# Attention and ternary layer on eight cores: the first batch's q split in halves, k's placements reordered, the second batch's values moved

## The diff under test

GpSimd makes the q split of the first batch in halves of 256 columns, with a wait for each half. k's low part is placed by ScalarE ahead of the raw copy and not behind it. The two placements of k's middle part of stage 0 go from GpSimd to SyncE. The values of the second batch are computed behind the first scores, into bank 4, and are copied by ScalarE, no longer by VectorE. Four light matmuls are dropped. On ScalarE the middle part of q goes ahead of the copy of the first weight product.

```diff
-PLACED_BY_SP, PLACED_BY_ACT, PLACED_BY_POOL = 6, 1, 5
+PLACED_BY_SP, PLACED_BY_ACT, PLACED_BY_POOL = 8, 1, 3
+VALUES_AT = -9
-        values_banks = [banks[:, 2 + b, :] for b in range(BATCH)]
+        values_banks = [banks[:, 2, :], banks[:, RING, :]]
 # SyncE
             place(sp, 1, Q_SIDE, HIGH, gather_done[1])
             place(sp, 0, K_SIDE, HIGH, gather_done[0])
+            place(sp, 0, K_SIDE, MIDDLE, gather_done[0])
             place(sp, 1, K_SIDE, HIGH, gather_done[1])
 # TensorE, next_bank and scores
                 if n == 0:
+                    pe.wait_ge(v_read[1], 1)
+                elif n == 1:
                     pe.wait_ge(raw_read, 4)
...
                 elif step:
-                    pe.wait_ge(v_read, BATCH)
+                    pe.wait_ge(qk_read, 4 * PIECES[0])
+                    pe.wait_ge(v_read[0], 1)
 # TensorE, ahead of the loop
             values(0)
-            light(PAUSE, 0)
+            light(PAUSE - 1, 0)
             raw_projection(0)
-            light(PAUSE, 0)
+            light(1, 0)
             join_weights(2)
             raw_projection(1)
-            pe.wait_ge(qk_read, 4 * PIECES[0])
-            values(1)
-            light(2, 0)
+            light(1, 0)
 # TensorE, in the loop, behind scores and weighted_values
+                if at == VALUES_AT:
+                    pe.wait_ge(raw_read, 1)
+                    values(1)
 # ScalarE
             high(0, Q_SIDE)
+            middle(0, Q_SIDE)
             round_read(0)
-            middle(0, Q_SIDE)
             high(0, K_SIDE)
             middle(0, K_SIDE)
             round_read(1)
-            raw_copy(0)
             act.wait_ge(fills, 4)
             place(act, 0, K_SIDE, LOW, placed_by_act)
+            raw_copy(0)
...
+                if at == VALUES_AT:
+                    act.wait_ge(v_full, 2)
+                    act.copy(v_nat[:, 1, :, :], values_banks[1].rearrange("p (t d) -> p t d", d=D)).then_inc(v_read[1], 1)
 # VectorE
-            for b in range(BATCH):
-                dve.wait_ge(v_full, b + 1)
-                dve.tensor_copy(v_nat[:, b, :, :], values_banks[b].rearrange("p (t d) -> p t d", d=D)).then_inc(v_read, 1)
+            dve.wait_ge(v_full, 1)
+            dve.tensor_copy(v_nat[:, 0, :, :], values_banks[0].rearrange("p (t d) -> p t d", d=D)).then_inc(v_read[0], 1)
 # GpSimd
             def minus_high(b, side):
-                pool.wait_ge(part_ready[b][side][HIGH], PIECES[b])
-                pool.tensor_tensor(rope_rest[:, side, :], rope_r[:, b, side, :], parts[:, b, side, HIGH, :], ALU.subtract) \
-                    .then_inc(rest_ready[b][side], PIECES[b])
+                for n in range(PIECES[b]):
+                    pool.wait_ge(part_ready[b][side][HIGH], n + 1)
+                    pool.tensor_tensor(rope_rest[:, side, piece(b, n)], rope_r[:, b, side, piece(b, n)],
+                                       parts[:, b, side, HIGH, piece(b, n)], ALU.subtract).then_inc(rest_ready[b][side], 1)
 # low() likewise
             place(pool, 0, Q_SIDE, MIDDLE, placed_by_pool)
             place(pool, 0, Q_SIDE, LOW, placed_by_pool)
-            place(pool, 0, K_SIDE, MIDDLE, placed_by_pool)
```

More of the change, by code:

```diff
@@ L285, in body @@
         v_full = sem("v_full")
-        v_read = sem("v_read")
+        v_read = [sem(f"v_read{b}") for b in range(BATCH)]
         v_staged = sem("v_staged")
@@ L372, in place @@
         def place(queue, m, side, part, done):
-            queue.wait_ge(part_ready[0][side][part], 1 if part == LOW and side == Q_SIDE else PIECES[0])
+            queue.wait_ge(part_ready[0][side][part], PIECES[0])
             rows = slice(GH * HD * m, GH * HD * (m + 1))
@@ L386, in spread @@
                 step = terms[1] - terms[0] if len(terms) > 1 else 1
-                sp.wait_ge(part_ready[b][side][part], 1 if part == LOW and side == Q_SIDE else PIECES[b])
+                sp.wait_ge(part_ready[b][side][part], PIECES[b])
                 src = parts[:, b, side, part:part + 1, :].to_broadcast([P, len(terms), SEQ])
@@ L950, in minus_high @@
             def minus_high(b, side):
-                pool.wait_ge(part_ready[b][side][HIGH], PIECES[b])
                 if b:
-                    pool.wait_ge(part_ready[0][side][LOW], PIECES[0] if side == K_SIDE else 1)
-                pool.tensor_tensor(rope_rest[:, side, :], rope_r[:, b, side, :], parts[:, b, side, HIGH, :], ALU.subtract) \
-                    .then_inc(rest_ready[b][side], PIECES[b])
+                    pool.wait_ge(part_ready[0][side][LOW], PIECES[0])
+                for n in range(PIECES[b]):
+                    pool.wait_ge(part_ready[b][side][HIGH], n + 1)
+                    pool.tensor_tensor(rope_rest[:, side, piece(b, n)], rope_r[:, b, side, piece(b, n)],
+                                       parts[:, b, side, HIGH, piece(b, n)], ALU.subtract).then_inc(rest_ready[b][side], 1)
             def low(b, side):
-                pool.wait_ge(part_ready[b][side][MIDDLE], PIECES[b])
-                pool.tensor_tensor(parts[:, b, side, LOW, :], rope_rest[:, side, :], parts[:, b, side, MIDDLE, :], ALU.subtract) \
-                    .then_inc(part_ready[b][side][LOW], 1)
+                for n in range(PIECES[b]):
+                    pool.wait_ge(part_ready[b][side][MIDDLE], n + 1)
+                    pool.tensor_tensor(parts[:, b, side, LOW, piece(b, n)], rope_rest[:, side, piece(b, n)],
+                                       parts[:, b, side, MIDDLE, piece(b, n)], ALU.subtract).then_inc(part_ready[b][side][LOW], 1)
             def turn(side):
@@ L1003, in stage_values @@
                 b, g = divmod(m, GROUPS)
-                pool.wait_ge(v_read, b + 1)
+                pool.wait_ge(v_read[b], 1)
                 if m >= V_SLOTS:
```

## The program it belongs to

```python
# x (16, 512, 128); wq, wk, wv, wo, weight (128, 128); 16 heads of 8
xq, xk = rope(x @ wq.T), rope(x @ wk.T)
xv = x @ wv.T
probs = softmax(einsum('bqhd,bkhd->bhqk', xq, xk) / sqrt(8))
out = einsum('bhqk,bkhd->bqhd', probs, xv) @ wo.T
x = layernorm(x + out)
x = layernorm(x + x @ sign(weight).T)
```

## Where the time went without the edit

| | us |
|---|---|
| median of 3 runs (lowest, highest) | 123.0 (122.68, 124.47) |
| the profiled execution's own time | 122.74 |
| its span, slowest of 8 cores (fastest) | 120.9 (119.6) |
| TensorE busy | 112.5 (93%) |
| VectorE busy | 95.0 (79%) |
| ScalarE busy | 88.6 (73%) |
| GpSimd busy | 42.2 (35%) |
| in the chain that ended last | PE 85%, ACT 8%, DVE 1% |

### Its profile

The page is one execution under the profiler, slowest core; times in us unless marked ns, Lnnn a source line. Parts: engine busy times, 40 slices in busy tenths (PEclk is TensorE's granted clock), DMA queues, the critical chain, the costliest instruction groups (busy, mean ns, idle before and its releaser), DMA issues.

```text
span 120.9 us, 2424 instructions; the slowest of 8 cores (119.6 to 120.9 us)
## 1 busy us (share of the span) xinstructions
PE 112.5 (93%) x870; PEld 39.1 (32%) x870; DVE 95.0 (79%) x115; ACT 88.6 (73%) x187; POOL 42.2 (35%) x116
## 2 busy tenths in 40 slices
PE   6999899999999999998999999899999999999740
PEld 2253535425222222222322222322222242332420
DVE  6328944999999899998999999899999882450360
ACT  4032652353899999998899999889999887883471
POOL 1262799989620934311302112031130130006040
PEclk9999999999999999999999999999999999999996
DMA  3860144834764865943006006003400000000202
GB/s 94 204 241 0 43 105 102 219 58 127 140 179 122 234 173 125 236 99 85 11 5 166 18 5 166 16 5 88 96 0 11 3 5 2 4 5 0 87 0 87
DMA packets 10156, 10.18 MB, mean 84 GB/s; under 512 B 2300, under 2 KB 7712, under 8 KB 10144
## 3 DMA queue, kind: packets, MB, share of 16 engines
q1 hardware_dynamic: 9552, 9.46, 30.9%
q0 software_dynamic: 256, 0.26, 1.0%
q10 hardware_dynamic: 336, 0.30, 0.8%
HBM read 4.25 MB, written 4.72 MB: 74 GB/s over the span
## 4 chain that ended last, share of the span: by engine, by line
PE 85%; ACT 8%; DVE 1%; issue 1%; POOL 1%; POOLq 1%
PE banks L521 22%; PE banks L481 17%; PE banks L501 10%; PE banks L555 6%; PE banks L531 6%; PE banks L592 4%; ACT probs L737 4%; PE banks L608 3%; PE banks L603 3%; PE banks L588 3%; PE banks L538 2%; PE banks L596 2%; PE banks L629 2%; PE banks L546 1%; PE banks L623 1%; ACT o_sum L804 1%
## 5 line engine op out<-in xcount | busy, mean ns | idle before, releaser
L860 DVE TENSOR_REDUCE neg_max<-banks 128x2 f32<-128x1024 f32 x64 | 74.6, 1220 | 2.1 <-PE banks L501 1.8
L737 ACT ACTIVATE probs<-banks 128x512 f32<-128x512 f32 x128 | 68.4, 597 | 5.7 <-PE banks L481 3.5
L481 PE MATMUL banks<-qk_slot 64*128 64x512 bf16 x128 | 38.2, 383 | 1.3 <-ACT probs L737 1.3
L501 PE MATMUL banks<-qk_slot 64*128 64x512 bf16 x128 | 35.9, 382 | 0.0
L521 PE MATMUL banks<-probs,v_slot 128*32 128x256 f32 x400 | 31.3, 390 | 0.0
L994 POOL CAST max_parts<-neg_max 128x8 bf16<-128x8 f32 x16 | 3.1, 191 | 48.3 <-DVE neg_max L860 48.2
L481 PEld LDWEIGHTS banks<-qk_slot 64*128 64x128 bf16 x128 | 8.7, 93 | 27.0 <-ACT probs L737 18.8
L521 PEld LDWEIGHTS banks<-probs,v_slot 128*32 128x32 f32 x400 | 8.2, 108 | 17.3 <-issue 9.7
L501 PEld LDWEIGHTS banks<-qk_slot 64*128 64x128 bf16 x128 | 6.8, 93 | 3.6 <-DVE neg_max L860 2.2
L531 PE MATMUL banks<-probs,v_slot 128*32 128x512 f32 x56 | 7.0, 601 | 0.0
L592 PE MATMUL banks<-warm 128*128 128x512 bf16 x13 | 5.5, 594 | 0.9 <-POOL warm L936 0.9
(11 more groups left out here) (86 smaller groups left out, 109.4 us busy)
## 6 DMA issues: line engine op xcount, KB each, us to landing
qk_slot<-qk_scr SPq DMA_DIRECT2D x12, 256.0 KB, 3.7
qk_scr<-parts SPq DMA_DIRECT2D x4, 384.0 KB, 4.8
qk_scr<-qk_slot SPq DMA_DIRECT2D x4, 256.0 KB, 4.1
qk_scr<-parts SPq DMA_DIRECT2D x4, 256.0 KB, 4.2
x_all<-x_t SPq DMA_DIRECT2D x2, 256.0 KB, 3.8
qk_scr<-parts SPq DMA_DIRECT2D x4, 128.0 KB, 3.9
qk_slot<-parts SPq DMA_DIRECT2D x15, 32.0 KB, 1.9
qk_slot<-parts POOLq DMA_DIRECT2D x8, 32.0 KB, 1.9
```

The lines of the kernel that those rows point to most:

```text
L481: pe.matmul(bank, qk_slot[rows, m, 1, u, P * c:P * c + P], qk_slot[rows, m, 0, u, :], start=True, stop=True).then_inc(t_full, 1)
L501: mm = pe.matmul(pair[:, h, :], qk_slot[rows, m, 0, u, P * c:P * c + P], qk_slot[rows, m, 1, u, :], start=True, stop=True)
L737: act.activation(probs[:, m % 2, c, u, h, :], next(shifted_banks), ACT.Exp, scale=SCALE).then_inc(p_ready, 1)
L860: dve.tensor_reduce(neg_max[:, n % 3, :, c], score_pair(step), AX.X, ALU.max, negate=True).then_inc(s_read, 1)
```

## Timing with the edit

Run time stayed within half a per cent, up by 0.41%.

The kernel with the change takes 123.3 us (median of 21 executions) where the one before takes 122.83 us (median of 21 beside them): the ratio is 1.0041, 95% interval 1.0031 to 1.0052, half a microsecond slower.

The account below looks back on a forecast made before the run. The prediction took TensorE's own queue to bound the kernel where the change acts: first scores 0.6 us earlier, everything behind them put off by the values' 1.0 us, 0.4 us later in all, 123.4 us, range 122.3 to 124.6 us.

Parts of the forecast that it names:

- The step that SyncE's queue decides the first scores: Ahead of the first scores: SyncE's eleventh placement starts at 17.7 us, lands at 19.6 us, and the scores start then.
- The step that the values come back in full between first and second scores: Between first and second scores, where TensorE has no idle time either, the moved second values put everything behind off by 1.0 us.
- The step that the halves on GpSimd gain nothing: Ahead of the first scores: GpSimd's earlier split ends sooner than SyncE's eleventh placement lands (19.6 us), so it gains nothing.
- the light matmuls: On TensorE ahead of the first scores: four light matmuls at 0.25 us are removed, 1.0 us of work.
- that the first scores come 0.6 us earlier: At the end of TensorE's wait for SyncE's eleventh placement: first scores at 19.6 instead of 20.2 us.
- that a shift of the first scores and of the early steps reaches the end almost whole: From the first scores on, VectorE's 64 maxima run nearly without a gap, 74.6 us with 2.1 us idle, passing shifts on.
- The way to the other side: SyncE's placements come faster once GpSimd issues fewer, the eleventh by 18.3 us; TensorE never waits: 122.0 us; no separate chance.
- The risk to the clock: Ahead of the scores TensorE idles for about 1.3 us; that the granted clock falls by it was a small risk.

## Review

### Why the prediction was right

The prediction said 123.4 us; the kernel took 123.3 us, and 0.5 us more than before (ratio 1.0041, 1.0031 to 1.0052), where 0.4 us had been forecast. That the two times lie within 0.1 us is in part luck: the 0.4 us were added to 123.0 us, and the kernel before took 122.8 us over more executions.

The main cause: TensorE's queue bounds this part of the kernel, and the change puts a wait of 1.0 to 1.2 us into it (0.7 us on one core), for a placement that SyncE issues later than the others, and moves 1.0 us of work, the second batch's values, from before the wait to behind it. The removed work ahead of the scores made TensorE ready 1.6 us earlier; the wait leaves 0.45 us of that, and the values behind it cost more than that. Either removal cures it: with the second values computed ahead of the first scores again the end of the trace came 1.1 us earlier than in the changed kernel, with k's middle part placed by GpSimd again 1.0 us. Both put back came to about the same end, not to twice the gain, as the wait and the work that fits into it are the same microsecond.

Below, times "after the projection" are counted from TensorE's first projection of q, and the 19th maxima (near 41 us of the span) are a point of VectorE's work that every kernel reaches with the same idle time of 0.3 us before it.

Point by point:

- The step that SyncE's queue decides the first scores: it was read from 15 issues at 0.64 us each and 1.9 us to landing that the eleventh would land 12.1 us after the first projection of q. It landed there (17.21 + 1.87 us with the projection at 6.96 us is 12.12 us; 11.98 to 12.14 us over the eight cores), and TensorE started 0.14 us later. The pace did not change when GpSimd issued fewer. The Trainium skill, page "DMA: Bandwidth & Descriptors", section "Issuing engines are not separate DMA queues", says that issuing from several engines saves only the sequencer's time for initiating, usually small beside the DMA. These traces agree on what is saved, and differ on its size: at 0.64 us an issue against 1.9 us to landing, two issues moved from one sequencer to another decided a microsecond.
- The step that the values come back in full between first and second scores: from the first scores to the 19th maxima the trace takes 0.96 us longer, 1.0 us was forecast. It is the combination that costs. With the values moved alone, nothing else of the change, that stretch is as much longer, but the first scores came 0.89 us earlier, without a wait, and the 19th maxima only 0.07 us later than before (ratio 1.0013, 0.9993 to 1.0033).
- The step that the halves on GpSimd gain nothing: right. They bring GpSimd's placements forward by 1.3 us, and with the split in one piece and ScalarE's old order again the kernel kept its time (ratio 1.0048, 1.0031 to 1.0066). That holds for this kernel only: once k's middle part is GpSimd's again, its last placement of stage 0 lands 10.1 to 10.2 us after the projection with the halves, and in the kernel before, with the split in one piece, it lands at 11.2 us or later. ScalarE's earlier placement of k's low part was not tried by itself; with four light matmuls fewer in the kernel before, and that placement in its old place, nothing waited for it.
- Mis-sized: the light matmuls, taken as 0.25 us each from a group of three that takes 0.75 us in the chain. Groups of two and of one take 0.53 and 0.32 us, so one more costs 0.21 us and 0.1 us belongs to the change of weights; the kernel before without the four had its first scores 0.86 us earlier, not 1.0 us. The Trainium skill, page "TensorE: Matmul & The Clock Gate", section "Part 2: What happens when you issue a matmul", gives 216 ns as the gap between matmuls of 512 columns, and the trace agrees at 0.21 us.
- Missed: ScalarE's new order, q's middle part ahead of the copy of the first weight product. It starts that copy 0.18 us later (4.77 for 4.59 us after the projection) and TensorE's next matmul 0.17 us later (5.08 for 4.91 us). Core 2 before, then after: the projection, that matmul, and the last light matmul ahead of the scores:

```profile
6.46 1.89 PE L623 MATMUL banks<-x_all,wq 128*128 128x256 f32 x8
...
11.37 0.49 PE L568 MATMUL banks<-wf_cen,centre 128*128 128x128 f32 x2 [0.35 <-ACT wf_cen L758]
...
18.55 0.60 PE L608 MATMUL banks<-warm 32*32 32x512 bf16 x2
```

```profile
6.96 1.89 PE L628 MATMUL banks<-x_all,wq 128*128 128x256 f32 x8
...
12.04 0.49 PE L573 MATMUL banks<-wf_cen,centre 128*128 128x128 f32 x2 [0.53 <-ACT wf_cen L764]
...
17.68 0.39 PE L613 MATMUL banks<-warm 32*32 32x512 bf16 x1
```

So TensorE was ready 11.11 us after the projection where it had been 12.69 us, 1.58 us earlier and not 1.9 us: 0.86 us for the light matmuls and 0.89 us for the values, less 0.17 us. With ScalarE's old order and the split in one piece it was ready at 10.94 us, 0.17 us earlier again. Seven of the eight cores have these numbers; on core 4 the middle part itself waits for GpSimd's first half of the split, which starts 3.5 us after the projection and not 3.0 us as GpSimd is not yet done with work on the weights; the copy starts at 5.16 us and TensorE is ready at 11.50 us. The wait for the placement hid all of it, and the sum came out right: TensorE idled for 1.0 to 1.2 us, where 1.3 us had been forecast.

- Mis-sized: that the first scores come 0.6 us earlier; it was 0.45 us. The 0.14 us from landing to the first matmul were left out.
- Overstated: that a shift of the first scores and of the early steps reaches the end almost whole. What reaches it is TensorE's work up to there, in any order. With k's middle part on GpSimd, putting the values ahead as well made the first scores 0.75 us later and the end 0.2 us earlier. And of the 0.86 us that four fewer light matmuls gave in the kernel before, 0.6 us reached the end: 0.2 us went into a wait of the second scores for VectorE's copy of the second values and 0.1 us into one for GpSimd's rope of the second batch, and two cores lost 0.6 and 1.1 us waiting for the DMA of the first maxima.
- The way to the other side was priced at 122.0 us, for placements that come in time. With k's middle part on GpSimd they came only about 0.1 us late, and that kernel took 122.1 to 122.6 us.
- The risk to the clock: none was seen. The kernel after is granted 1.00 from 10 to 98 us on all eight cores, through an idle of up to 1.16 us.

### What to carry to other kernels

Work taken from a full engine is won only if what it waits for next is there by then: before shortening a queue, count the issues ahead of the last DMA of that wait, times the issue time, plus the landing. If a wait remains, put work in front of it rather than behind it; the same microsecond of matmuls was free ahead of the placement and cost its full length behind it. And compare cores from a common event when their inputs land a microsecond apart.

### What the runs showed of the hardware

Issuing a small DMA (32 KB) with a strided destination took SyncE 0.62 to 0.65 us each on average, whether GpSimd issued 8 or 6 in the same stretch, and landing took 1.9 us as the median in all kernels. TensorE's first scores started 0.13 to 0.14 us behind the landing that they waited for.

A 16 KB DMA of maxima, 1.8 us from issue to landing as the median, needed 4.17 us on one core and 3.61 us on another in the kernel before without four light matmuls, with three large ones (384, 256 and 128 KB) issued on the same queue right behind it. The same three follow it on the other six cores, where it took 1.8 to 2.4 us. In the changed kernel with both parts put back, the second such DMA took 3.1 and 3.7 us on two cores. TensorE waited for it on these four cores, for 0.3 to 1.1 us. What held it up was not tried.
